# A graph network on one core: sums carried by an identity product, running counts together, ranking and staircase by products

**Trace summary.** How to read it: one execution, slowest core, us unless ns; L and a number is a source line. 1 busy time by engine, 2 the same in 40 slices (tenths; PEclk the granted TensorE clock), 3 DMA queues, 4 the chain that set the end, 5 groups by cost and what they waited for, 6 DMA issues and landing times. The chain is left out here.

```text
span 5906.2 us, 74557 instructions
## 1 busy us (share of the span) xinstructions
PE 2657.3 (45%) x19171; PEld 1832.0 (31%) x19172; DVE 2521.6 (43%) x5017; ACT 662.1 (11%) x1473; POOL 2490.6 (42%) x2522
## 2 busy tenths in 40 slices
PE   0233223232652344444444453454555554455598
PEld 0133223231552233333333332232333333333232
DVE  8531111111775344454444455344444444444500
ACT  0011101110540011011011011000000100010100
POOL 0266666666001545454455440544444444444100
PEclk9855555555555555555555555555555555555699
DMA  0343333332543333333333330222222222222355
GB/s 17 101 115 118 108 108 125 101 122 73 104 86 56 101 94 100 89 99 98 95 95 99 90 88 16 73 67 67 69 68 67 69 69 67 67 68 67 121 203 202
DMA packets 532547, 537.42 MB, mean 91 GB/s; under 512 B 213344, under 2 KB 369878, under 8 KB 532172
## 3 DMA queue, kind: packets, MB, share of 16 engines
q1 hardware_dynamic: 243292, 289.80, 16.5%
q0 software_dynamic: 81072, 115.82, 8.4%
q10 hardware_dynamic: 208000, 130.01, 7.4%
HBM read 377.41 MB, written 159.59 MB: 91 GB/s over the span
## 5 line engine op out<-in xcount | busy, mean ns | idle before, releaser
L1415 POOL DMA_INDIRECT rows<-nodes_xl,id_slot x832 | 824.7, 991 | 1146.5 <-ACT id_slot L1432 558.0
L1415 POOL DMA_INDIRECT rows<-nodes_kv,id_slot x832 | 820.8, 986 | 880.1 <-ACT id_slot L1432 346.3
L748 POOL DMA_INDIRECT msg_by_src<-message,place_slot x832 | 829.1, 997 | 393.5 <-issue 334.5
L1611 DVE SCALAR_TENSOR_TENSOR running_counts<-running_counts,same_block,counts_p 128x128 f32<-128x128 f32 x1040 | 358.3, 345 | 1314.1 <-remote 792.4
L1770 PE MATMUL counts_p<-hot_blocks 128*128 128x128 bf16 x2080 | 562.9, 411 | 669.9 <-DVE running_counts L1611 489.5
L701 PE MATMUL picked<-X,hotT 128*128 x1664 | 369.6, 423 | 778.3 <-DVE hotT L674 397.3
L701 PEld LDWEIGHTS picked<-X,hotT 128*128 128x128 f32 x1664 | 359.3, 332 | 789.8 <-issue 789.8
L1770 PEld LDWEIGHTS counts_p<-hot_blocks 128*128 128x128 bf16 x2080 | 278.1, 148 | 885.6 <-DVE running_counts L1611 480.7
L1814 PE MATMUL sums<-parts,hot 128*128 128x68 bf16 (+1 forms) x4992 | 334.8, 251 | 337.8 <-DVE parts L1595 225.2
L656 DVE TENSOR_TENSOR message<-picked,w_dst 128x512 f32<-128x512 f32 x104 | 71.7, 690 | 924.8 <-remote 260.1
L1814 PEld LDWEIGHTS sums<-parts,hot 128*128 128x128 bf16 x4992 | 317.2, 166 | 387.1 <-issue 387.1
(11 more groups left out here) (380 smaller groups left out, 3429.2 us busy)
## 6 DMA issues: line engine op xcount, KB each, us to landing
adjacency<-running_counts ACTq DMA_DIRECT2D x1040, 64.0 KB
loc_all<-loc_by_cell SPq DMA_DIRECT2D x104, 512.0 KB
hotT<-hotT_by_step SPq DMA_DIRECT2D x208, 256.0 KB
hot<-hot_by_step SPq DMA_DIRECT2D x208, 256.0 KB
blocks<-adjacency SPq DMA_DIRECT2D x40, 1280.0 KB
hot_by_step<-hot ACTq DMA_DIRECT2D x104, 256.0 KB
hotT_by_step<-hotT ACTq DMA_DIRECT2D x104, 256.0 KB
rows<-msg_by_src SPq DMA_DIRECT2D x312, 68.0 KB
```

What stands on the lines that cost most here:

```text
L748: pool.indirect_dma_start(out=msg_dram, out_offset=bass.IndirectOffsetOnAxis(ap=ids[:, s, t:t + 1], axis=0), in_=rows[:, s, t, :], in_offs ...
L1415: pool.indirect_dma_start(out=rows[:, j, t, :], out_offset=None, in_=table, in_offset=bass.IndirectOffsetOnAxis(ap=ids[:, j, t:t + 1], axis=0)
L1611: v.scalar_tensor_tensor(runs[:, r, q, :], before_it, same[:, bass.ds(J * BBODY + (count_from + q), 1)], counts_p[:, q - HALVES[q >= len(H ...
```

**Timings so far.**

| what | before |
|---|---|
| median of runs | 5934.09 us |
| profiled execution, its own time | 5908.03 us |
| its span in the trace | 5906.2 us |
| PE busy / weight loads | 2657.3 / 1832.0 us |
| DVE busy | 2521.6 us |
| POOL busy | 2490.6 us |
| ACT busy | 662.1 us |
| granted TensorE clock, mean | 0.58 of full |

**Computes.**

```python
agg0[src]  += exp(-w) * x[dst]                        # layer 0: weighted sum
s = (Q[dst] . K[src]) / 4 + ef @ We.T + be            # layer 1: attention, 4 heads
e = leaky_relu(xl[src] + xr[dst]) @ att               # layer 2: attention, 1 head, own loop
a = softmax of s (or e) over the edges of one dst;  out[dst] += a * V[src]
agg[src] += h[dst];  h = (agg / deg + h) @ W + b      # layer 3, twice: mean over neighbours
```

**Modification.** Three parts of the kernel change.

`rank`: the edges are turned by TensorE so that 128 neighbouring edges lie across the lanes. Per tile, hits are counted by products, one scan over 96 lanes makes the running totals, which are split into bytes; products of hits and bytes give places, and 25 predicated copies keep those of the hit tile. ScalarE makes the record's other three words.

`block_staircase`: ranks of cells come from comparisons in bf16 summed by products; the flags are made per cell in 9 columns and go through DRAM; transposes are copied out by VectorE and ScalarE in turn, between the subtractions.

`attend`: ScalarE copies `sums` to `total`; the next window's `sums` is opened by `ident` times `total` (f32), in the third step of the window rather than the second; a step's running counts follow each other; layer 2 adds its linear term on VectorE and not by a product.

```diff
 # rank, VectorE
-step(tensor_tensor(hit[:], tile.to_broadcast([P, NT, CHUNK]), lane..., ALU.is_equal))
-step(tensor_reduce(count[:], hit[:], AX.X, ALU.add))
-with dve.Fori(0, NT // 5) as i:
-    for q in range(5):
-        nc.vector.tensor_tensor_scan(run[:, v, :], ones..., hit[:, v, :], base[:, v], ALU.mult, ALU.add)
-step(nc.vector.tensor_tensor(run[:], run[:], hit[:], ALU.mult))
-step(nc.vector.tensor_reduce(place[:], run[:].rearrange("p v e -> p e v"), AX.X, ALU.add))
+for t in range(NT):
+    v.tensor_scalar(hit[:, t, :], tile[:], float(t), None, ALU.is_equal).then_inc(hits, 1)
+dve.wait_ge(counted, 1)
+step(v.tensor_tensor_scan(upto[:], ones..., in_column[:, 0:CHUNK], 0.0, ALU.mult, ALU.add))
...
+for t in range(NT):
+    dve.wait_ge(made, t + 1)
+    if t > 0:
+        dve.wait_ge(placed, t)
+    v.copy_predicated(place[:], hit[:, t, :], place_p[:, t % 2, 0:CHUNK]).then_inc(placed, 1)
 # rank, TensorE
+for t in range(NT):
+    pe.wait_ge(hits, t + 1)
+    for lo, hi in PIECES:
+        nc.tensor.matmul(in_column[:, lo:hi], to_tile[:, t, :], hit[:, t, lo:hi], start=t == 0, stop=t == NT - 1)
...
+for t in range(NT):
+    if t >= 2:
+        pe.wait_ge(placed, t - 1)
+    for lo, hi in PIECES:
+        nc.tensor.matmul(place_p[:, t % 2, lo:hi], earlier[:], hit[:, t, lo:hi], start=True, stop=False)
+    for lo, hi in PIECES:
+        nc.tensor.matmul(place_p[:, t % 2, lo:hi], of_tile[:, t, :], bytes_h[:, lo:hi], start=False, stop=True)
 # block_staircase, VectorE
-for b in range(BCB):
-    step(v.tensor_scalar(less[:], ends[:], cell[:, b:b + 1], None, ALU.is_lt))
-    step(v.tensor_reduce(k_b[:, b:b + 1], less[:], AX.X, ALU.add))
-for t in range(1, NT + 1):
-    step(v.tensor_scalar(hit[:], blk[:], float(t * NT), None, ALU.is_ge))
-    step(v.tensor_tensor(s_t[:], s_t[:], hit[:], ALU.add))
+for b in range(G4):
+    v.tensor_scalar(below[:, b, 0:WIDE + 1], cells[:], ends[:, b:b + 1], None, ALU.is_gt).then_inc(below_made, 1)
+step(v.tensor_tensor(past[:], blk..., firsts..., ALU.is_ge))
+step(v.tensor_reduce(s_t[:], past[:], AX.X, ALU.add))
...
 # attend, VectorE to ScalarE
-def flush(w):
-    dve.wait_ge(closed, w + 2)
-    dve.wait_ge(rescaled, w * 2 + 2)
-    v.tensor_tensor(total[:], total[:], sums[:], ALU.add).then_inc(flushed, 1)
+def flush(w):
+    act.wait_ge(closed, w + 2)
+    act.wait_ge(rescaled, w * 2 + 2)
+    nc.scalar.copy(total[:], sums[:]).then_inc(flushed, 1)
 # attend, TensorE: in step 2 of the window, was step 1
 def open_sums(w):
-    if not (isinstance(w, int) and w == 0):
-        pe.wait_ge(flushed, w)
+    pe.wait_ge(rescaled, w * 2 + 2)
     for b in range(4):
-        nc.tensor.matmul(sums[:, b * 512:(b + 1) * 512], nothing[:, 0:P], nothing[:], start=True, stop=False)
+        nc.tensor.matmul(sums[:, b * 512:(b + 1) * 512], ident[:], total[:, b * 512:(b + 1) * 512], start=True, stop=False)
 # attend, VectorE: a step's cells, were spread between the softmax's operations
+def chain(i, j, half):
+    dve.wait_ge(counted, J * n_halves + half + 1)
+    for q in HALVES[half]:
+        v.scalar_tensor_tensor(runs[:, r, q, :], before_it, same[...], counts_p[...], ALU.mult, ALU.add).then_inc(chained, 1)
+        dve.wait_ge(chained, J * BBODY + (q + 1))
 # layer 2's score, and its product in turn_scores
+step(v.tensor_tensor(to, to, rows[:, :, D + 1], ALU.add))
-nc.tensor.matmul(ST[0:R, :], linear, ident[:], start=True, stop=False)
```

More of the change, by code:

```diff
@@ L183, in rank @@
[L183 to L187, removed]
+                QUADS = 3
+                rows_q = 32 * QUADS
+                ROWS = -(-CHUNK // P)
+                spare_row = CHUNK - (ROWS - 1) * P
+                rows_in = [P] * (ROWS - 1) + [spare_row]
+                rec = sbuf("rec", [P, ROWS, P, REC], ctx=r)
@@ L188, in rank @@
+                total = sbuf("total", [rows_q, 1], ctx=r)
+                ahead = sbuf("ahead", [rows_q, 1], ctx=r)
+                through = sbuf("through", [NT, NT], ctx=r)
+                totals_b = sbuf("totals_b", [NT, P], ctx=r)
+                in_column = psum("in_column", [rows_q, 2 * 512], r)
+                small_p = psum("small_p", [P, 512], r)
+                place_p = psum("place_p", [P, 2, 2 * 512], r)
+                PIECES = [(0, 512), (512, CHUNK)]
                 with nc.Block() as block:
@@ L189, in rank @@
                     loaded = [sem(f"loaded{i}", r) for i in range(3)]
-                    filled, stored = sem("rec_filled", r), sem("rec_stored", r)
-                    ew, counted, summed = sem("exp_w", r), sem("counted", r), sem("summed", r)
-                    own, scanned = sem("dve_own", r), sem("scanned", r)
+                    stored, ew, own, hits, counted, totals, summed, weights_made, spread, split, made, placed, kept = (
+                        sem(n, r) for n in ("rec_stored", "exp_w", "dve_own", "hits", "counted", "totals", "summed", "weights_made",
+                                            "spread", "split", "places_made", "placed", "ends_kept"))
@@ new lines, in _ @@
+                        nc.scalar.copy(of_tile[:], weight_q[:].unsqueeze(2).to_broadcast([rows_q, NT, P])).then_inc(spread, 1)
+                        act.wait_ge(loaded[0], 32)
+                        nc.scalar.copy(rec[:, :, :, 0], s_i[:]).then_inc(kept, 1)
+                        act.wait_ge(loaded[1], 32)
+                        nc.scalar.copy(rec[:, :, :, 1], d_i[:]).then_inc(kept, 1)
+                        act.wait_ge(loaded[2], 32)
+                        nc.scalar.activation(rec[:, :, :, 2], w_f[:], ACT.Exp, scale=-1.0).then_inc(ew, 1)
@@ L211, in _ @@
                         step = serial(dve, own)
[L212 to L220, removed]
@@ L238, in _ @@
[L238 to L241 removed]
+                        v = nc.vector
+                        for to in (s_i, d_i, w_f):
+                            v.memset(to[:, ROWS - 1, :], 0).then_inc(cleared, 1)
@@ new lines, in _ @@
+                        step(v.memset(weight_q[:], 0.0))
+                        for q in range(QUADS):
+                            at = slice(32 * q, 32 * q + NT)
+                            step(v.tensor_scalar(weight_q[at, :], ident[at, at], float(256 ** q), None, ALU.mult))
+                        dve.sem_inc(weights_made, 1)
+                        step(v.tensor_copy(earlier[:], before[:]))
+                        step(v.memset(to_tile[:], 0.0))
+                        flat = to_tile[:].rearrange("p v m -> p (v m)")
@@ new lines, in _ @@
+                        for q in range(QUADS):
+                            step(v.memset(flat[:, 32 * q:32 * q + (rows_q + 1) * (NT - 1) + 1:rows_q + 1], 1.0))
+                        step(v.memset(below[:], 0.0))
+                        for q in range(QUADS):
+                            step(v.tensor_copy(below[:, 32 * q:32 * q + NT], before[0:NT, 0:NT]))
+                        step(v.tensor_tensor(through[:], before[0:NT, 0:NT], ident[0:NT, 0:NT], ALU.add))
+                        dve.wait_ge(loaded[0], 32)
@@ new lines, in _ @@
+                        step(v.tensor_copy(src_ends[:], small_p[:, 64:64 + NT]))
+                        step(v.scalar_tensor_tensor(first_i[:], upto[:], ahead[:], in_column[:, 0:CHUNK], ALU.add, ALU.subtract))
+                        for q in range(QUADS):
+                            at = slice(32 * q, 32 * q + 32)
+                            step(v.tensor_scalar(bytes_i[at, :], first_i[at, :], 8 * q, 255, ALU.arith_shift_right, ALU.bitwise_and))
+                        v.tensor_copy(bytes_h[:], bytes_i[:]).then_inc(split, 1)
@@ new lines, in _ @@
+                        dve.wait_ge(hits, NT)
+                        for t in range(NT):
+                            dve.wait_ge(made, t + 1)
+                            if t > 0:
+                                dve.wait_ge(placed, t)
+                            v.copy_predicated(place[:], hit[:, t, :].bitcast(mybir.dt.uint16), place_p[:, t % 2, 0:CHUNK]
+                                              ).then_inc(placed, 1)
+                        dve.wait_ge(turned_back, 1)
+                        back = place_p[:, 1, 0:ROWS * P].rearrange("q (b e) -> q b e", e=P)
@@ L243, in _ @@
+                        step(v.tensor_copy(rec[:, 0:ROWS - 1, :, 3], back[:, 0:ROWS - 1, :]))
+                        v.tensor_copy(rec[0:spare_row, ROWS - 1, :, 3], back[0:spare_row, ROWS - 1, :]).then_inc(filled, 1)
                     @block.tensor
                     def _(pe):
[L245 to L248, removed]
+                        pe.wait_ge(tiled, 1)
@@ new lines, in _ @@
+                        for b, m in enumerate(rows_in):
+                            ins = nc.tensor.transpose(place_p[:, 0, b * P:b * P + m], tile_f[0:m, b, :], ident[0:m, 0:m])
+                        ins.then_inc(turned, 1)
+                        for t in range(NT):
+                            pe.wait_ge(hits, t + 1)
+                            for lo, hi in PIECES:
```

(105 more changed lines are left out.)

186 lines of the change are left out of this document (88 added, 98 removed).

**Effect.** Slower: a run takes 1.5% more time than it did.

| what | before | after |
|---|---|---|
| median of 10 runs each | 5935.77 us (5902.96 to 5945.87) | 6013.57 us (5998.83 to 6044.77) |
| ratio, 95% interval | | 1.0146 [1.0122, 1.0169] |
| profiled execution, its own time / its span | 5908.03 / 5906.2 us | 5998.23 / 5996.4 us |

A forecast was written before the change was run, and what follows sets the result against it. Ranking and staircase were taken as bound by VectorE, the attention layers by a chain between TensorE and VectorE. 5934 - 75 - 24 + 52 = 5887 us; expected 5885 us, range 5790 to 5985.

The forecast's parts named there:

- Ranking saves 75 us: Ranking, shift to last copy: 142 us becomes an estimated 65 (comparisons 14, copies and products 30, rest 21), saving about 75.
- The block staircase takes 44 us and saves 24: Block staircase: 68 us becomes 44 through counts as products, copies shared with ScalarE and no one-lane tail; saves 24.
- The identity product takes 8.3 us a window, of which 4.4 stick out: Attention: opening sums takes eight f32 passes of 1.04 us, 8.3 instead of 1.87; some 4.4 us per window exposed.
- The rival that had the product as the danger: Attention: all 4.4 us exposed in 52 windows, 229 us against 99 saved, 6064 us; slower by over 0.5% had chance 0.21.
- Running counts kept together leave the softmax steps 1.3 us sooner: Attention: grouped counts free VectorE's softmax steps of cells, an estimated 1.3 us sooner in each of two steps per window.
- The net of product and counts is 1 us a window, 52 us: Both attention layers: identity product against grouped counts and accumulation leaving VectorE, net loss 1 us per window, 52 in all.
- What is saved ahead of the attention layers is saved in the end: Ranking and block staircase: savings of 75 and 24 us were subtracted in full from the kernel's time.

**Why the prediction was wrong.**

The main cause of the slower time is the grouping of the running counts, which the prediction had booked as a gain. Added alone to a kernel with the new ranking and staircase, it cost 98 us (6031.74 against 5933.26 us), 75 of them in layer 1 and 22 in layer 2. Point by point:

- *Ranking saves 75 us, from an estimate of 65 us for its new form.* Right in kind, too small: it takes 55.4 us, and the work ahead of the first staircase became 87 us shorter. The 25 comparisons took 6.93 us and not 14.
- *The block staircase takes 44 us and saves 24.* Right: 44 us, and the stretch from its start to layer 1 became 23 us shorter.
- *The identity product takes 8.3 us a window, of which 4.4 stick out.* Too large. It takes 5.70 us in a window of layer 1 (733 ns a pass over the kernel, where 1036 ns was assumed from a like product), and the row from which 3.87 us were read as TensorE's wait for VectorE puts them down to "issue", not to VectorE. Put in the place of a product with zeros it cost 20 us over 52 windows; all of the new handling of the sums cost 15 us (5948.06 against 5933.26). The rival that had the product as the danger, 6064 us, named a slower time for the wrong reason.
- *Running counts kept together leave the softmax steps 1.3 us sooner.* This is the step that failed. The softmax operations wait for TensorE and ScalarE between them, and spread counts fill those waits. Kept together, four counts, 1.8 us, stand behind the step's last softmax operation and ahead of the next step's weighing. The weighing frees the row buffers for GpSimd, so gathers begin later: GpSimd's idle time ahead of layer 1's gathers that the weighing releases grew from 380.9 to 436.0 us, 2.3 us a wait. That most of the cost needs the gathers was tested: with one row tile in eight gathered in layer 1, grouping cost the layer 22 us and not 75. That it goes by the weighing's release alone is not shown: the waits for the row numbers, which ScalarE copies, grew as well, from 346.3 to 386.4 us. The forecast looked at which operation comes sooner on VectorE, and not at what VectorE's operations release.
- *The net of product and counts is 1 us a window, 52 us.* 113 us were measured (15 and 98). The sum had 4.4 us a window for the product and 2.6 against it for the counts; alone they cost 0.3 and 1.9 us. Two large errors of opposite sign nearly cancelled, so the net is closer than its parts by luck.
- *What is saved ahead of the attention layers is saved in the end.* This was taken for granted, and it failed too, for half of what was saved. With ranking and staircase alone changed, on a chip on which the kernel before takes 5928.12 us, the kernel took 5872.9: 55 us gained, though the changed stages became some 110 us shorter. Layer 1, the same code, took 52 us more (1736.9 against 1685.0) at the same busy times and granted clock. The loss is in a wait at the head of the loop: VectorE's idle time there, for signals of TensorE that come late while GpSimd gathers, went from 130.5 to 243.2 us. What sets its length stays open: a pause of VectorE of 2.4 us at the loop's head, there in 11 of 13 passes before and gone with the new stages, is a candidate that no run tested.

The account, then: 110 us gained ahead of layer 1, 52 lost again in layer 1 with the attention untouched, 98 lost by the grouped counts and 15 by the new sums. That makes 55 us slower, where 78 and 89 were measured. The parts come from different chips, and the remaining 23 to 34 us were not run apart: the parts acting together, layer 2's linear term moved to VectorE, or differences between chips.

**What to carry to other kernels.**

Small operations that sit in the waits of a serial chain can be nearly free there, as the running counts were here; before they are gathered into one block, look at what the block will stand ahead of, and at which other engine's buffers that frees. A gain in one stage is booked only when the stages behind it, though unchanged, have been read again: here the waits of an untouched loop took back half of it. When the time moves and busy times hardly do, the line of the operation that releases the transfers, with its idle time and count, is the place to compare.

**What the runs showed of the hardware.**

- With the new ranking and staircase alone, VectorE's waits at the head of layer 1's loop were about 20 us long in a burst of gathers: TensorE's last product ahead of one such wait is recorded as ended at 2352.3 us, its signal came at 2369.1 and VectorE's operation on it began at 2369.3, while GpSimd issued 16 indirect gathers 1.25 us apart from 2346.2 to 2365.9. With one gather in place of eight a step, the same operation waited 93.5 us in 26 waits, 3.6 us each, all put down to TensorE.
- In such a burst TensorE's products came one by one, some 0.7 us or a multiple of it apart (2421.44, 2422.16, 2422.88, 2423.60, 2424.31 us, with the counts grouped as well), with idle time put down to "issue". With few gathers 24 of the same products took 1.47 us in one run.
- The instruction queue's loads in layer 1 differ with the program: 65 of 8 KB in the kernel before, 10 after and 10 with the new ranking and staircase alone. Fewer loads did not go with a shorter layer: it took 1685.0 us with 65 and 1736.9 with 10.
- One kernel, two chips: new ranking and staircase alone took 5933.26 and 5872.9 us, and the kernel before them 6006.44 and 5928.12 us.
- A product of f32 with 512 columns took between 590 and 1222 ns a pass in the kernel after, 592 in the median.
